# Convolution rows fetched during the transposes into the image's buffer, and four slots for evicted packs

### What is the reference?

```python
# layer 0: q = groupnorm(x)
key = softmax(einsum('bchw,oc->bohw', q, K_w) + K_b, over the pixels)
filters = einsum('bcn,bnk->bck', q, key)                 # 7x7 for each image and channel
filters = conv1_w @ relu(layernorm(conv0_w @ filters + conv0_b)) + conv1_b
x = x + depthwise_conv7x7(q, filters)                    # groups = b*c, padding 3
# layer 1: q = groupnorm(x)
A, Bm, Vm = WA@q + bA, softmax(WB@q + bB), softmax(WV@q + bV)   # 128 channels each
x = x + WR @ ((A @ Bm.T) @ Vm) + bR
```

### What does the change do?

The rows no longer pass through three slots. 28 of the 32 packs get a place of their own in X, seven in each tile (x is not needed there from the store of `normalized` on), three in XS and the last in N. For image 0 the four tiles of X are filled by four large fetches, issued as soon as `normalized` is stored, ahead of the wait for the end of the transposes; the last four packs follow after that wait. For image 1 only two tiles (14 packs) are filled in that way, and the other 18 packs come one by one, pack k + 14 at pack k. TensorE waits for one semaphore for each place, and the fetches no longer wait for packs. Evicted packs have four slots instead of two: two in YS, two in N. The waits for the last stores are counted for four slots.

```diff
-X_RING, R_RING, T_RING, Y_RING, B_RING = 3, 3, 2, 2, 4
+R_RING, T_RING, Y_RING, B_RING = 3, 2, 4, 4
+XN_OWN = 2
...
+X_PACKS = HW * 2 // (PACK * XROW)
+XS_PACKS = PACKS - 1 - CT * X_PACKS
+WHOLE = (CT, 2)
...
+        def evicted(s):
+
+            if s < XN_OWN:
+                return YS[:, s, :]
+            at = 3 * PHASED - (s - XN_OWN + 1) * 2 * CHUNK
+            return N[:, at:at + 2 * CHUNK].bitcast(F32)
...
+        def rows_home(k):
+
+            t, n = divmod(k, X_PACKS)
+            if t < CT:
+                return t, X[:, t, :].bitcast(F16), n * PACK * XROW
+            n = k - CT * X_PACKS
+            if n < XS_PACKS:
+                return CT, XS[:, :], n * PACK * XROW
+            return CT + 1, N[:, 2 * PHASED:3 * PHASED], 0
+
+        def rows_landed(i, which):
+
+            one_by_one = 0 if which < WHOLE[1] else (X_PACKS if which < CT else XS_PACKS if which == CT else 1)
+            return 16 * (1 + i * (one_by_one or 1))
...
                 sp.wait_ge(nd_stored, (2 * i + 1) * CT * 16)
                 apart(sp)
 
+                def fetch_rows(k, packs):
+
+                    which, home, at = rows_home(k)
+                    rows = home[:, at:at + packs * PACK * XROW].rearrange("p (c n) -> p c n", n=XROW)
+                    sp.dma_start(rows, bass.AP(ND, k * PC * NROW, [[XROW, P], [GC * NROW, packs * PACK], [1, XROW]])
+                                 ).then_inc(rows_in[which], 16)
+
+                for t in range(WHOLE[i > 0]):
+                    fetch_rows(t * X_PACKS, X_PACKS)
+
                 sp.wait_ge(filters_done, i * NT + NT)
                 apart(sp)
-
-                def fetch_x(k):
-
-                    if k >= X_RING:
-                        sp.wait_ge(pack_done, i * PACKS + k - X_RING + 1)
-                    sp.dma_start(bass.AP(XS, k % X_RING * PACK * XROW, [[XS_SIZE, P], [XROW, PACK], [1, XROW]]),
-                                 bass.AP(ND, k * PC * NROW, [[XROW, P], [GC * NROW, PACK], [1, XROW]])
-                                 ).then_inc(xs_in[k % X_RING], 16)
+                if i == 0:
+                    fetch_rows(CT * X_PACKS, XS_PACKS)
+                    fetch_rows(PACKS - 1, 1)
...
                     ahead = k + PAIR
+                    if i and k + WHOLE[1] * X_PACKS < PACKS:
+                        fetch_rows(k + WHOLE[1] * X_PACKS, 1)
...
-                    if k >= X_RING:
-                        fetch_x(k)
...
                     for grp in range(PACK):
                         at, n = slice(grp * PIX, (grp + 1) * PIX), k * PACK + grp
-                        act.activation(YS[:, s, at], bank[k % B_RING][:, at], ACT.Identity,
+                        act.activation(evicted(s)[:, at], bank[k % B_RING][:, at], ACT.Identity,
...
-                    pe.wait_ge(xs_in[k % X_RING], (i * per_image + used + 1) * 16)
+                    pe.wait_ge(rows_in[rows_home(k)[0]], rows_landed(i, rows_home(k)[0]))
...
-                                rhs = bass.AP(XS, at, [[XS_SIZE, P], [AH, AV], [1, nb]])
+                                rhs = rows_of(k, grp, e * AH + xl * XPART + b0 + f - 1)[:, :, 0:nb]
```

More of the change, by code:

```diff
@@ L74 @@
 F_SCALE = 8.0
-X_RING, R_RING, T_RING, Y_RING, B_RING = 3, 3, 2, 2, 4
+R_RING, T_RING, Y_RING, B_RING = 3, 2, 4, 4
+XN_OWN = 2
 OUTS = CT * CHUNKS
 IN_RING, OUT_RING = 4, 3
+X_PACKS = HW * 2 // (PACK * XROW)
+XS_PACKS = PACKS - 1 - CT * X_PACKS
+WHOLE = (CT, 2)
+assert XS_PACKS > 0 and X_PACKS * PACK * XROW + AH <= 2 * HW
 XS_SIZE = 4096
@@ L204, in conv_attention_program @@
         TW = sb("TW", [P, ARENA], F16)
-        YS = sb("YS", [P, Y_RING, CHUNK], F32)
+        YS = sb("YS", [P, XN_OWN, CHUNK], F32)
         CWf = RAW[:, 0:2 * CT * C].bitcast(F32).rearrange("p (t o) -> p t o", t=CT)
@@ L234, in conv_attention_program @@
         tail = max(4 * NT * KK, NR * 4 * QKV)
-        assert tail + 6 * CHUNK <= ARENA and Y_RING == 2 and NR == 4
+        assert tail + 6 * CHUNK <= ARENA and NR == 4
         X1IN = [XS[:, k * 2 * CHUNK:(k + 1) * 2 * CHUNK].bitcast(F32) for k in range(1, IN_RING)] + [
@@ L243, in conv_attention_program @@
         XN1 = [N[:, CT * PHASED - (r + 1) * 2 * CHUNK:CT * PHASED - r * 2 * CHUNK].bitcast(F32) for r in range(NR)]
-        xs_used = X_RING * PACK * XROW
+        xs_used = XS_PACKS * PACK * XROW
         assert xs_used + 2 * CT * KK <= XS_SIZE
@@ L339, in conv_attention_program @@
         fr_stored = [sem(f"fr_stored{t}") for t in range(CT)]
-        xs_in = [sem(f"xs_in{k}") for k in range(X_RING)]
+        rows_in = [sem(f"rows_in{h}") for h in range(CT + 2)]
         raw_first, raw_in = sem("raw_first"), [sem(f"raw_in{k}") for k in range(R_RING)]
@@ L428, in pixels, with rows_of @@
             return bass.AP(N, plane(layer, t, nt, lo), [[CT * NROW, P], [1, PIX]])
+        def rows_home(k):
[9 more added lines that the diff above has]
+            return 16 * (1 + i * (one_by_one or 1))
+        def rows_of(k, grp, at):
+            _, home, start = rows_home(k)
+            at += start + grp * XROW
+            return home[:, at:at + AV * AH].rearrange("p (a h) -> p a h", h=AH)
         def raw_slot(k):
@@ L562, in store_filters @@
                                  ).then_inc(signal, 16)
-                for k in range(X_RING):
-                    fetch_x(k)
                 store_filters(0, 0, PAIR * PC, fr_first_stored)
@@ L597, in image @@
                 for s in range(Y_RING):
-                    sp.wait_ge(y_out[s], ((i + 1) * PACKS - Y_RING) // Y_RING * 16)
+                    sp.wait_ge(y_out[s], ((i + 1) * PACKS - 2 + Y_RING - 1 - s) // Y_RING * 16)
                     apart(sp)
@@ L980, in image @@
                     act.dma_start(bass.AP(YD[i], k * PACK * YPITCH, [[PIX, P], [YPITCH, PACK], [1, PIX]]),
-                                  YS[:, s, :].rearrange("p (g n) -> p g n", g=PACK)).then_inc(y_out[s], 16)
+                                  evicted(s).rearrange("p (g n) -> p g n", g=PACK)).then_inc(y_out[s], 16)
                     if tile_at(k, Y_FIRST) is not None:
@@ L1642, in image @@
                     c = i * PACKS + k
-                    per_image, used = uses(X_RING, k)
-                    pe.wait_ge(xs_in[k % X_RING], (i * per_image + used + 1) * 16)
+                    pe.wait_ge(rows_in[rows_home(k)[0]], rows_landed(i, rows_home(k)[0]))
                     if c >= B_RING:
@@ L1656, in image @@
                                 lhs = bass.AP(home, at, [[tp, P], [1, P]])
-                                at = (k % X_RING * PACK + grp) * XROW + e * AH + xl * XPART + b0 + f - 1
-                                rhs = bass.AP(XS, at, [[XS_SIZE, P], [AH, AV], [1, nb]])
+                                rhs = rows_of(k, grp, e * AH + xl * XPART + b0 + f - 1)[:, :, 0:nb]
                                 mm = pe.matmul(o, lhs, rhs, start=(n == 0 and wl == 0 and xl == 0),
```

### What did one profiled run look like?

One profiled execution on the slowest core, in us unless ns is written; L12 is line 12 of the kernel. 1 busy time (PEld: TensorE's weight loads), 2 busy tenths in 40 slices (PEclk: granted clock), 3 DMA queues, 4 the chain that ended last, 5 costly groups with the idle time before them and its releaser, 6 DMA issues.

```text
span 802.8 us, 19332 instructions; the slowest of 8 cores (792.7 to 802.8 us)
## 1 busy us (share of the span) xinstructions
PE 609.4 (76%) x7832; PEld 504.7 (63%) x7832; DVE 531.5 (66%) x1057; ACT 407.0 (51%) x891; POOL 209.9 (26%) x206
## 2 busy tenths in 40 slices
PE   0234772988969979699877686588979997789995
PEld 0234762988969965376433485588979885456641
DVE  4775755465748664899778875464666774684486
ACT  0767771332336576775757466032325567586500
POOL 2777050000002213632576401000001222453200
PEclk9966795999989999799999787699999999989998
DMA  8836213989998941093199992689999974000038
GB/s 265 317 152 234 57 47 97 252 208 243 270 250 193 247 127 45 25 333 116 40 251 292 298 340 85 182 245 221 262 284 218 218 172 131 1 2 1 1 129 290
DMA packets 147082, 143.37 MB, mean 179 GB/s; under 512 B 42416, under 2 KB 128944, under 8 KB 141744
## 3 DMA queue, kind: packets, MB, share of 16 engines
q1 hardware_dynamic: 104208, 109.89, 47.4%
q10 hardware_dynamic: 42784, 32.24, 16.0%
HBM read 81.27 MB, written 60.82 MB: 177 GB/s over the span
## 4 chain that ended last, share of the span: by engine, by line
PE 38%; DVE 20%; DMA 18%; ACT 10%; issue 5%; SPq 4%; ACTq 2%; POOL 1%; DVEq 0%; POOLq 0%
PE bank L1683 14%; PE bank L1659 13%; DMA XS<-normalized 7%; DMA convolved<-YS 4%; SPq L554 4%; DMA TW<-convolved 4%; DVE N L1487 4%; PE bank L1582 3%; ACT N L826 3%; ACT YS L976 3%; DVE TW L1363 2%; PE bank L1602 2%; DVE N L1132 2%; DVE RAW L1480 2%; DVE ST L1173 2%
## 5 line engine op out<-in xcount | busy, mean ns | idle before, releaser
L976 ACT ACTIVATE YS<-bank,VB 128x128 f32<-128x128 f32 x256 | 96.1, 454 | 172.7 <-PE bank L1659 104.4
L1659 PE MATMUL bank<-XS,TW 128*128 128x120 f16 (+1 forms) x2304 | 147.7, 230 | 46.2 <-DMA XS<-normalized 25.0
L1659 PEld LDWEIGHTS bank<-XS,TW 128*128 128x128 f16 x2304 | 143.3, 104 | 48.6 <-DMA XS<-normalized 26.5
L1683 PE MATMUL bank<-N 128*128 128x384 f16 x768 | 146.7, 339 | 10.9 <-DVE N L1144 7.1
L1659 PE MATMUL bank<-XS,VB 128*128 128x120 f16 (+1 forms) x2304 | 134.7, 220 | 5.0 <-DVE VB L1363 2.5
L1659 PEld LDWEIGHTS bank<-XS,VB 128*128 128x128 f16 x2304 | 130.6, 98 | 5.5 <-issue 4.6
L1683 PEld LDWEIGHTS bank<-N 128*128 128x128 f16 x768 | 77.5, 102 | 59.4 <-DVE N L1144 7.9
L716 POOL TENSOR_TENSOR N<-N 128x512 f16<-128x512 f32 x20 | 23.7, 1186 | 316.7 <-ACT N L826 316.7
L1363 DVE COPY TW<-RAW 32x1536 f16<-32x1536 f16 x88 | 49.6, 564 | 65.0 <-PE bank L1659 51.2
L826 ACT ACTIVATE N<-X,NRM 128x512 f32<-128x512 f32 (+1 forms) x96 | 72.8, 805 | 38.9 <-DMA convolved<-YS 20.4
L1173 DVE BATCH_NORM_STATS2 ST<-X 128x6 f32<-128x512 f32 x128 | 80.3, 678 | 9.2 <-DMA X<-convolved 5.4
(11 more groups left out here) (166 smaller groups left out, 950.0 us busy)
## 6 DMA issues: line engine op xcount, KB each, us to landing
XS<-normalized SPq DMA_DIRECT2D x64, 288.0 KB, 5.7
X<-x SPq DMA_DIRECT2D x16, 1024.0 KB, 15.9
convolved<-YS ACTq DMA_DIRECT2D x64, 256.0 KB, 5.1
X<-convolved ACTq DMA_DIRECT2D x56, 256.0 KB, 6.5
RAW<-filters SPq DMA_DIRECT2D x160, 60.0 KB, 4.7
normalized<-N SPq DMA_DIRECT2D x4, 2304.0 KB, 9.1
normalized<-N SPq DMA_DIRECT2D x8, 1152.0 KB, 16.3
out<-RAW SPq DMA_DIRECT2D x16, 512.0 KB, 5.0
```

Source lines behind the costliest of these rows:

```text
L976: act.activation(YS[:, s, at], bank[k % B_RING][:, at], ACT.Identity, scale=SCM[:, n:n + 1], bias=MCM[:, n:n + 1]).then_inc(ys_ready, 1)
L1659: mm = pe.matmul(o, lhs, rhs, start=(n == 0 and wl == 0 and xl == 0), stop=(n == len(blocks) - 1 and wl == 1))
L1683: mm = pe.matmul(o, pixels(1, t, nt, lo), wt[:, t, :], start=(fresh and t == tiles[0] and lo == 0 and wt is W1h), stop=(last and t == tile ...
```

### How fast was the old version?

| | |
|---|---|
| time, median of 3 runs | 811.48 us (805.41 to 811.94) |
| the profiled execution | 804.54 us, span of its slowest core 802.8 us |
| spans of the cores | 792.7 to 802.8 us |
| busy: TensorE, VectorE, ScalarE, GpSimd | 76%, 66%, 51%, 26% |
| bytes moved by DMA | 143.37 MB, mean 179 GB/s |

### Did it help?

Run time went down by 2.8%.

The changed kernel takes 784.41 us (median of 4 runs, 783.12 to 785.55), the kernel before 808.89 us (median of 4, 805.41 to 811.94). The medians differ by 24.5 us; the ratio is 0.9721, 95% interval 0.9685 to 0.9757, which of 808.89 us is 22.6 us, 19.7 to 25.5. (Every ratio here compares executions in the faster of the chip's two states; medians are of all executions, and on the chips of the experiments some of those were in the slower state.) The profiled execution of after took 785.55 us; that of before took 804.54 us, 4.4 us under its own median, so two traces side by side show only 19 us.

A forecast was written before the change was run, and what follows sets the result against it. TensorE was taken to set the convolution's pace only in stretches (some 131 us of over 150 per image), partly because it waits for rows. 25 + 6 + 5 = 36 us, less 7, leaves about 29: 783 us, range 771 to 797.

The forecast's parts named there:

- The strongest counter-case: Packs of each image: large fetches hold the filters' queue, TensorE's start slips 15 us, gain eaten up, kernel takes 815 us.
- 25 us for the wait: Convolution products, both images: 25.0 us of TensorE's idle time waiting for rows in XS is taken away.
- the lower clock that follows a wait: Convolution products after waits: 68.5 ns each instead of 57; some 3 us to regain for each image.
- The step that failed by size: Both images' packs: 7 us taken off for image 1's 18 packs of rows still moved, VectorE's Toeplitz copies and filter fetches.
- sum of 36 us: Convolution of both images: 25 for the row waits, 6 for the clock, 5 for the slots, before the 7 taken off.
- The step that failed by mechanism: the slots: End of each image's packs: of 5.2 us of waits for a slot perhaps half comes back per image; 5 in the sum.
- The forecast gain was 29 us: Convolution of both images: about 29 us remain of 36 after 7 off, all in stages that everything later waits for.

The follow-up runs named there:

- second profile: Changed kernel as it is, run again on another chip beside the follow-up kernels: 789.62 us, ratio 0.9698 to the kernel before at 816.91 us.

### Why was the prediction right, and where it was off?

**The main cause.** The time fell from 808.89 to 784.41 us because most of the fetches of the convolution's phase rows left the stage in which the DMA engines were full; about a third of the gain (8.7 us between the medians with four slots and with two) needed the four slots as well. The forecast, 783 us, named the first and made the second small. Two effects are in the moved fetches. The first is that TensorE no longer waits for rows: 12.0 us in image 0 and 9.8 us in image 1, counted after the first pack as means of eight cores, are gone. The second is that what else is fetched in that stage, tiles and filters, arrives in time. The second decides how much of the first is kept: with image 0 fetched like image 1 (14 packs early, 18 one by one in the stage) no product waited for rows, and its packs still took 149.4 us instead of 140.8, with the whole kernel at a ratio of 0.9845 to before instead of 0.9721. With image 1's 18 single fetches left out, its packs took 138.6 us instead of 147.1. For the tiles, which ScalarE fetches, this works through the shared DMA engines (from issue to landing 7.0 us, 5.9 without the single fetches); for the filters it may in part be that SyncE, which issues them, had the row fetches to issue too (94.2 us of issuing in image 1's packs, 68.3 without the single fetches). That share stays open.

**The start does not slip.** The strongest counter-case was that the large fetches would hold back the filters. The first product of image 0 came at 137.1 us, 137.6 before, and the time between the two images' packs is 216.4 us, 216.2 before. The DMA share in the transposes rose from 0.22 to 0.88 and did not slow them. The large fetches do hold SyncE's queue, but it is free again before the filters need it (start, length):

```profile
83.20 26.11 SPq L571 DMA_DIRECT2D X<-normalized  x4
...
127.29 0.80 SPq L598 DMA_DIRECT2D filters<-N  x2
```

**Wait and clock.** The forecast took 25 us for the wait, from the slowest core; the mean of eight is 21.8 us. It took 3 us for each image for the lower clock that follows a wait. In image 0 TensorE's idle time before these products fell from 16.4 to 6.1 us, the packs by 14.2, which leaves 3.9 us for the clock, whose mean rose from 0.959 to 0.989. In image 1 the idle time fell by 4.7 us and the packs by 4.8; the clock went from 0.970 to 0.966 and gave nothing, where 3 us were forecast. What a wait costs in clock, one place shows, in the run with two slots and the wait for tiles taken off VectorE: after an idle of 5.4 us the granted clock was 0.50 (1.2 GHz) for the first 3 us of products, and 72 products took 6.0 us; before the idle it was 1.00 and 72 took 4.2 us. The Trainium skill, in "TensorE: Matmul & The Clock Gate", section "HAM oscillation — how this bites in real kernels", describes waits for DMA that send the array back to its slow level of 1.2 GHz. The trace agrees, though here the last link of the wait was VectorE's copy and not a DMA.

**The step that failed by size: what image 1 gives back.** From its sum of 36 us the forecast took 7 us off in all, for image 1's remaining fetches, the Toeplitz copies and the filters. Measured, image 1 gave only 4.8 us of the 9.8 it had waited for rows. Its idle time before products fell only from 14.4 to 9.7 us: waits for Toeplitz copies rose from 3.8 to 8.2 us in their place. This is how one such wait reads in the changed kernel, image 1 (second profile, core 0; start, length, engine, line, idle before):

```profile
553.03 2.47 DVE L1207 BATCH_NORM_STATS2 ST<-X 128x6 f32<-128x512 f32 x4 [5.13 <-DMA X<-convolved]
...
555.42 2.29 DVE L1397 COPY TW<-RAW 32x1536 f16<-32x1536 f16 x4
...
557.85 4.42 PE L1691 MATMUL bank<-X,TW 128*128 128x128 f16 x40 [4.02 <-DVE TW L1397]
```

VectorE works in order. It waits 5.1 us for a finished tile to come back, measures four pieces, and only then copies the filters for which TensorE has begun to idle. With the statistics taken from constant data and that wait moved off VectorE, image 0's packs fell by another 5.1 us to 135.8; in image 1 only 1.3 us came back, since the filters themselves then came late (19 us of VectorE's waits, 7 before). The Trainium skill, in "DMA: Bandwidth & Descriptors", section "Issuing engines are not separate DMA queues", says that transfers issued from different engines run on the same 16 DMA engines and interleave. The runs agree: leaving out rows issued by SyncE cut VectorE's wait for tiles fetched by ScalarE from 10.4 to 3.1 us.

**The step that failed by mechanism: the slots.** They were credited with some 5 us, for ScalarE's wait for a slot at the end of each image's packs; TensorE, with four banks, was said to wait hardly at all for ScalarE. That is so (1.3 and 0.6 us in the two images before), and the wait for a slot did vanish, but the gain came by another way and is larger. On one chip, the changed kernel took 789.62 us and the same with two slots 798.31, 7.8 us of it in the packs. The kernel before with four slots gained nothing (ratio 0.9978, 0.9938 to 1.0018). The slots keep ScalarE on time, and VectorE waits for ScalarE: for the tiles that it fetches, or for the square root that it takes. In image 0 VectorE waited 9.8 us for tiles with two slots, 5.1 with four, and TensorE 9.9 us for VectorE's Toeplitz copies, 4.2 with four; with the wait for tiles removed, two slots brought 6.0 us of waiting for the root in its place, four none. While rows set the pace, none of this showed.

**The sum.** The forecast gain was 29 us from 811.48, 24 of it for the rows and 5 for the slots; the measured one is 24.5 us from 808.89 (22.6 by the ratio, 19 in the profiled executions). With two slots kept, moving the rows brought ratios of 0.9820 (0.9719 to 0.9921) and, on another chip, 0.9768 (0.9696 to 0.9840): 15 to 19 us of 808.89, not 24. The four slots then added 8.7 us between medians, not 5. So the rows were overrated and the slots underrated, and the two misses partly cancelled. That the time came out only 1.4 us off is also luck: the median of before had come down by 2.6 us with its fourth execution. What stays open: how the 4.4 us between the profiled execution of before and its median are spread over the stages.

### What carries over to other kernels?

Before taking a wait off a stage whose DMA engines are full, ask whether the fetches leave the stage or only the wait does: here rows fetched merely earlier, but still within it, kept under two fifths of the gain (5.6 of 14.2 us in image 0, 4.8 of 13.3 in image 1). Then look at what else stands ahead of the work that supplies the critical engine. An engine here takes its work in order, so a small statistic or a square root placed ahead of a copy passes on every delay to it. A deeper ring that is worth nothing alone can be worth something once the pace rises, so try the parts together as well as one by one.

### What was not expected of the hardware?

The four fetches of 2 MB during the transposes of image 0, at a DMA share of 0.79 to 0.93 over the cores, written into SBUF, cost TensorE nothing that the trace shows: 268 products from 80 to 100 us and 347 from 100 to 127 us, where the kernel before had 268 and 349 (means of eight cores), and the same start of the packs within 0.5 us. They did cost SyncE its time: on the slowest core it was held 26.1 us by issuing the four.

A modest cut in traffic bought much. Image 1's packs move 31.5 MB in the changed kernel (214 GB/s over 147.1 us), of which the 18 single fetches are 5.3 MB. Without them the mean DMA share fell only from 0.88 to 0.76, and the stage became 8.5 us shorter; part of that may be SyncE's time for issuing them, as said above.
